# Pool's first-chunk work before the feed-forward stage, and another bank order for part 6

### What is the reference?

```python
def step(S, inp):                       # attention, one token
    qt, kt, vt, bt, gt = inp
    S = S * jnp.exp(gt)[..., None, None]
    for i in range(nh):
        ki, vi, bi = (kt[:, :, i], vt[:, :, i], bt[:, :, i])
        kS = jnp.einsum('bhd,bhde->bhe', ki, S)
        S = S + bi[..., None, None] * (ki[..., None] * (vi - kS)[:, :, None, :])
    o = jnp.einsum('bhd,bhde->bhe', qt, S)
    return (S, o)
...
y = sum((xp[:, i:i + t, :] * w[:, i] for i in range(cs)))   # 4-tap convolution of x @ W
return jax.nn.silu(y)
...
hidden = jnp.einsum('bsd,df->bsf', x, W1) + b1              # feed-forward
imag = w_imag * jnp.sin(theta + hidden * 0.1)
act = jax.nn.relu(hidden + quantum_phase * imag * 0.1)
return jnp.einsum('bsf,fd->bsd', act, W2) + b2
```

### Which lines change?

Pool's functions `squares` and `decays` leave the chunk pipeline for the first chunk of a batch (q = 0) and are called from the code between the batches. The decay table is placed before the root of the second norm. The part 6 tiles and then the squares are placed between that root and the two bias adds of `tail_norm`. TensorE computes the banks of part 6 (n = EARLY - 1) in the order 3, 0, 1, 2 and puts the product of the second norm after bank 0 as its second item. ScalarE follows the order: it writes Pool's products after its second bank, does the first of four key activations after its third, and the other three after copying x2T. The table now waits for av_ps, since it shares memory with the cross attention's keys and values.

```diff
         def place(n, q):
-            return (q + 2) % BANKS if n == 0 else q
+            return (q + {0: 2, EARLY - 1: 1}.get(n, 0)) % BANKS
...
+            def decays(b, q):
+
+                if q > 0:
+                    pool.wait_ge(s["x_v"], 2 * (CH * b + q))
+                else:
+                    pool.wait_ge(s["eseg_a"], 4 * b + 4)
+                    if not first(b):
+                        pool.wait_ge(s["av_ps"], 2 * b)
...
-                    if stage:
-                        squares(q)
+                    if stage and q > 0:
+                        squares(b, q)
                         if c == 1 - SLOTS and mid:
                             mid()
-                        decays(q)
+                        decays(b, q)
...
             def tail_norm(b):
-                norm_root(b, 1)
                 for t in range(TT):
                     pool.wait_ge(s["x2_v"], 2 * b + t + 1)
                     pool.tensor_tensor(x2b[:, t, :], x2[:, t, :], fb2[:], ALU.add).then_inc(s["x2b_p"], 1)
...
+                if more:
+                    decays(b + 1, 0)
+                norm_root(b, 1)
+                if more:
+                    part(b + 1, EARLY - 1)
+                    squares(b + 1, 0)
                 tail_norm(b)
                 if more:
-                    part(b + 1, EARLY - 1)
                     chunks(b + 1, FIRST_STEPS, lambda: norm_root(b, 2))
...
-                for q in order:
+                for at, q in enumerate(order):
...
-                    if mid and q == (0 if banks else 1):
+                    if q == BANKS - 1:
+                        pool_src = src
+                    if n == EARLY - 1:
+                        if at == 1:
+                            taps(b, n, pool_src)
+                        if mid and at == 2:
+                            mid(0)
+                    elif mid and q == (0 if banks else 1):
                         mid()
-                    if q == BANKS - 1:
-                        taps(b, n, late, src)
+                    if n < EARLY - 1 and q == BANKS - 1:
+                        taps(b, n, src)
+                if late:
+                    late()
+                if mid and n == EARLY - 1:
+                    mid(1, 2, 3)
...
-                    if mid and q == (0 if banks else 1):
+                    if mid and q == (0 if banks or n == EARLY - 1 else 1):
                         mid()
```

More of the change, by code:

```diff
@@ L346, in part @@
                 pool.tensor_tensor(o, o, tap[1], ALU.add).then_inc(s["add_p"], 1)
-            def chunks(b, steps, mid=None, more=False):
[L349 to L370, removed]
@@ new lines, in squares @@
+            def squares(b, q):
+                pool.wait_ge(s["norm_ps"], (CH + 1) * b + q + 1)
+                pool.wait_ge(s["silu_a"], 4 * (CH * b + q) + 4)
+                kq = KQ[q % SLOTS]
+                pool.tensor_tensor(SQ, kq, kq, ALU.mult).then_inc(s["sq_p"], 1)
+            def decays(b, q):
[5 more added lines that the diff above has]
+                        pool.wait_ge(s["av_ps"], 2 * b)
+                    one = ones[0:BLK, 0:BLK].unsqueeze(1).to_broadcast([BLK, H, BLK])
+                    pool.tensor_tensor(wt[0:BLK, 0], one, one, ALU.subtract).then_inc(s["wt_p"], 1)
+                es = e_seg[:, H * q:H * q + H, :]
+                pool.tensor_tensor(DD[:, :, 0:L].rearrange("s h (t i) -> s h t i", i=NHH),
+                                   es.unsqueeze(3).to_broadcast([L, H, TOK, NHH]),
+                                   cst["strict"][:].rearrange("s (t i) -> s t i", i=NHH).unsqueeze(1).to_broadcast([L, H, TOK, NHH]),
+                                   ALU.mult).then_inc(s["dd_p"], 1)
+                pool.tensor_tensor(DD[:, :, L:P], es, cst["causal"][:].unsqueeze(1).to_broadcast([L, H, TOK]),
+                                   ALU.mult).then_inc(s["dd_p"], 1)
@@ L483, in _ @@
                 part(0, n)
+            decays(0, 0)
+            squares(0, 0)
             chunks(0, FIRST_STEPS)
@@ L530, in part, with taps @@
                     ins.then_inc(s["raw_a"], 1)
-                    if mid and q == (0 if banks else 1):
-                        mid()
-                    if q == BANKS - 1:
-                        taps(b, n, late, src)
-            def taps(b, n, late, src):
+                    if q == BANKS - 1:
[6 more added lines that the diff above has]
+                    elif mid and q == (0 if banks else 1):
+                        mid()
+                    if n < EARLY - 1 and q == BANKS - 1:
[4 more added lines that the diff above has]
+                    mid(1, 2, 3)
+            def taps(b, n, src):
                 if n > 0 or not first(b):
@@ L540, in taps @@
                 act.wait_ge(s["pad_v"], b + 1)
-                if late and n == EARLY - 1:
-                    late()
                 for j in range(POOL_TILES):
@@ L548, in taps @@
                 ins.then_inc(s["prod_a"], 1)
-                if late and n < EARLY - 1:
-                    late()
             def decays(b):
@@ L570, in stage_kq, with first_keys @@
                       ACT.Silu).then_inc(s["silu_a"], 1)
-            def first_keys(b):
+            def first_keys(b, parts):
                 act.wait_ge(s["yln_v"], 3 * TT * b - TT)
-                stage_kq(b, 0)
+                stage_kq(b, 0, parts)
             def gate_out(b, q):
@@ L838, in between @@
                 tail_values(b)
-                part(b + 1, 6, mid=lambda: first_keys(b + 1), late=lambda: tail_x2(b))
+                part(b + 1, 6, mid=lambda *parts: first_keys(b + 1, parts), late=lambda: tail_x2(b))
                 tail_ffn(b)
```

### What does the profiler show before the change?

How to read it: one execution, slowest core, us unless ns; L and a number is a source line. 1 busy time by engine, 2 the same in 40 slices (tenths; PEclk the granted TensorE clock), 3 DMA queues, 4 the chain that set the end, 5 groups by cost and what they waited for, 6 DMA issues and landing times.

```text
span 4570.3 us, 168690 instructions
## 1 busy us (share of the span) xinstructions
PE 4091.5 (90%) x67616; PEld 3495.5 (76%) x67616; DVE 3349.4 (73%) x9272; ACT 2816.9 (62%) x7622; POOL 2084.0 (46%) x2135
## 2 busy tenths in 40 slices
PE   6988989889898898988989898898988989889896
PEld 5877868778687776877778787787877868778685
DVE  5777677776777777777777876778777687777774
ACT  5666666656566565665666656566665666656664
POOL 3625435254452543535345353453635436354360
PEclk8999989999899998999999888998989989999898
DMA  3011020110201111010110201102011020110200
GB/s 123 6 57 46 31 72 13 57 38 31 73 13 57 37 40 64 13 66 28 40 64 13 74 20 39 64 13 74 20 46 58 13 77 17 48 55 22 68 6 22
DMA packets 40222, 196.56 MB, mean 43 GB/s; under 512 B 5744, under 2 KB 16256, under 8 KB 18816
## 3 DMA queue, kind: packets, MB, share of 16 engines
q1 hardware_dynamic: 39424, 185.50, 12.0%
HBM read 181.29 MB, written 4.19 MB: 41 GB/s over the span
## 4 chain that ended last, share of the span: by engine, by line
PE 70%; issue 11%; POOL 7%; ACT 7%; DVE 4%; SPq 0%; POOLq 0%; DMA 0%; DVEq 0%; ACTq 0%
PE bank L899 15%; PE bank L1076 6%; PE bank L1084 5%; PE bank L983 5%; PE bank L1123 5%; PE bank L1017 4%; PE bank L1105 3%; PE bank L1115 3%; PE bank L935 2%; ACT state_all L547 2%; PE bank L926 2%; PE bank L1096 2%; PE bank L1056 2%; PE bank L1028 2%; PE bank L1059 2%
## 5 line engine op out<-in xcount | busy, mean ns | idle before, releaser
L899 PE MATMUL bank<-xT,w_part 128*128 128x256 f32 x4096 | 1000.0, 402 | 6.5 <-DVE co L1462 3.7
L899 PEld LDWEIGHTS bank<-xT,w_part 128*128 128x128 f32 x4096 | 814.6, 202 | 162.2 <-issue 34.4
L1462 DVE SCALAR_TENSOR_TENSOR co<-bank,conv_w,co 128x253 f32<-128x253 f32 (+2 forms) x2016 | 799.4, 473 | 142.8 <-ACT co L529 142.8
L342 POOL TENSOR_TENSOR state_all<-state_all 128x512 f32<-128x512 f32 x112 | 141.9, 1267 | 963.7 <-ACT state_all L547 963.7
L529 ACT ACTIVATE co<-bank,conv_w 128x256 f32<-128x256 f32 x896 | 369.7, 479 | 253.7 <-PE bank L899 253.4
L614 ACT ACTIVATE desk<-bank 96x256 f16<-96x256 f32 x512 | 193.1, 377 | 343.1 <-PE bank L1017 340.9
L1545 DVE STREAM_TRANSPOSE desk<-desk 96x256 f16<-96x256 f16 x512 | 223.3, 436 | 159.9 <-ACT desk L614 152.5
L410 POOL TENSOR_TENSOR r_and_v<-space,c_ones 32x256 f32<-32x256 f32 x384 | 276.7, 721 | 120.8 <-PE bank L1076 92.7
L1017 PE MATMUL bank<-desk 32*32 32x64 f16 (+1 forms) x15360 | 267.0, 187 | 59.6 <-POOL desk L375 22.4
L380 POOL TENSOR_TENSOR space<-c_eye_b,space 96x256 f32<-96x256 f32 x128 | 92.8, 725 | 484.5 <-DVE space L1553 484.5
L1017 PEld LDWEIGHTS bank<-desk 32*32 32x32 f16 x15360 | 191.8, 93 | 143.8 <-issue 111.4
(11 more groups left out here) (247 smaller groups left out, 10204.7 us busy)
## 6 DMA issues: line engine op xcount, KB each, us to landing
w_part<-in_w_parts SPq DMA_DIRECT2D x160, 1024.0 KB, 4.9
xT<-in_xT SPq DMA_DIRECT2D x16, 256.0 KB, 5.0
x_tok<-in_x SPq DMA_DIRECT2D x16, 256.0 KB, 2.7
out_x<-x SPq DMA_DIRECT2D x16, 256.0 KB, 2.8
ctx_sb<-in_ctx SPq DMA_DIRECT2D x16, 77.0 KB
w_o<-in_w_o SPq DMA_DIRECT2D x1, 1024.0 KB, 4.9
xwq<-in_xwq SPq DMA_DIRECT2D x1, 512.0 KB, 6.1
xwk<-in_xwk SPq DMA_DIRECT2D x1, 512.0 KB, 6.2
```

What stands on the lines that cost most here:

```text
L899: ins = MM(bank[GATE_BANKS[q] if n == EARLY else 4 + q][:, T * j:T * j + T], w_part[e][:, k, o:o + DH], xT[:, k, :], start=(k == 0), stop= ...
L1462: v.scalar_tensor_tensor(o, src[:, j, 0:T - late_by], conv_w[:, tile, k:k + 1], o, ALU.mult, ALU.add).then_inc(s["tap_v"], 1)
```

### How fast was the old version?

| | |
|---|---|
| median of 3 | 4577.61 us (4566.8 to 4597.56) |
| profiled execution, its own time | 4572.15 us |
| its span | 4570.3 us |
| mean granted TensorE clock | 0.913 |
| busy: PE, DVE, ACT, POOL | 90%, 73%, 62%, 46% |
| chain that ended last | PE 70%, issue 11%, POOL 7%, ACT 7%, DVE 4% |

### Did it help?

Run time went down by 0.52%.

The changed kernel takes 4544.15 us, the median of 8 runs (4537.51 to 4551.22). The kernel before took 4567.07 us beside it (8 runs). The ratio is 0.9948, with a 95% interval of 0.9929 to 0.9966: 23 us faster, half a per cent, where 59 us were forecast. (The forecast time of 4519 us was counted from the first median of the kernel before, 4577.61 us of 3 runs; measured beside the changed kernel it is 10.5 us lower.)

What follows compares the result with a forecast made beforehand. Between batches a chain that changes hands was taken as the bound, VectorE's in the feed-forward stage. 4.1 + 1.0 - 1.2 = 3.9 us a batch, times 15, gave 59 us, so 4519 us; 8 in 10 between 4485 and 4560 us.

Steps and rivals of the forecast that it cites:

- The gain, 4.1 + 1.0 us from VectorE: Feed-forward stage, per batch: second sine argument and two activations get back 4.1 us, the fraction ahead an estimated 1.0 us.
- The first fraction stays slow: VectorE's feed-forward stage: no gain on the first fraction, since Pool's squares and two bias adds will fall beside it.
- TensorE waits 1.2 us: Start of part 6: ScalarE still reads bank 3, now first, so second norm and feed-forward stage start 1.2 us later.
- ScalarE's key activations move without adding to the chain: Between batches: ScalarE's key activations change place at no cost to the chain; no term in the sum.
- TensorE has nearly 5 us of idle time to give there: Feed-forward stage: TensorE's idle time of nearly 5 us lets most of the 59 us saving arrive.

### Why was the prediction wrong in size?

The sum was 4.1 + 1.0 - 1.2 = 3.9 us saved in each of 15 batch changes, 59 us in all. Measured were 23 us. The range of 4485 to 4560 us held the time, the direction was right, and so was the size of VectorE's gain; what was set against it was too small. The main cause: the bank order 3, 0, 1, 2 of part 6, sized at 1.2 us a batch change, costs 2.3 us. With part 6 in the order 0, 3, 1, 2 and all else as changed, the kernel took 4509.3 us, 35 us less, where 18 us had been allowed for. A smaller loss, the slow norm scaling, wasn't in the sum at all: with it removed alone the kernel took 4535.3 us, 9 us less. With both removed it took 4502.37 us, 65 us less than the kernel before. The two misses, 17 and 9 us, are 26 of the 36 us that were lacking. The other 10 us have no cause of their own: 5 us are the difference between the batch changes' 28 us and the medians' 23 us, and the runs of one kernel spread over 14 us and more.

- **The gain, 4.1 + 1.0 us from VectorE: right in size.** The second sine argument went from 2.27 to 0.69 us, two activations from 3.44 to 0.88 us, and the fraction ahead of them from 1.45 to 0.43 us: 5.2 us. TensorE's wait for the first activation fell from 54.5 to 2.3 us, from 3.5 us to none in each batch change. From the start of the feed-forward product to the second half of the dot products a batch change takes 5.1 us less. With the decay table moved alone, the activations fell as far, TensorE's second feed-forward product started 2.6 us earlier, and the kernel took 24 us less.
- **"The first fraction stays slow", beside squares and bias adds: half right.** Its sine argument took 1.64 us before and takes 1.10 us beside Pool's bias adds in 10 of the 15 batch changes; in the other 5, where the feed-forward product was slow and VectorE late, it takes 0.69 us, with Pool idle. This part of the gain wasn't in the sum.
- **"TensorE waits 1.2 us" for bank 3: the wait is right, its price is the step that failed.** The wait measured 1.22 us in each batch change, but 7 of 15 had a stretch at a lowered clock right behind it (16 matmuls took 5.41 us in place of 3.72 us) and 5 more had one in the feed-forward product; the kernel before had none in either place. With the bank order 0, 3, 1, 2 none had one in part 6 and 2 had one in the product. So the price is 1.3 us of waiting and 1.0 us of clock, 35 us of the kernel.
- **No term for the norm: missed.** Pool's part 6 adds were moved from a place beside VectorE's fractions to a place beside the norm's scaling, which took 2.63 us in place of 0.74 us. This delays x2's transposes by 1.9 us, but only 0.6 us a batch change (9 us of the kernel) are left of it at the gate's projections, behind the feed-forward stage. With the scaling quick again 0.9 of the 1.9 us go to ScalarE, which copies the transposes late in any case, and most of the rest to Pool's squares, which then fall beside VectorE's first fractions. The forecast asked what the squares and bias adds land on, and didn't ask it of the part 6 adds.
- **"ScalarE's key activations move without adding to the chain": right in the changed kernel,** where the product waits 0.69 us for ScalarE (0.85 us before). Once the norm is quick again the wait is 1.6 us, so this is the next limit.
- **"TensorE has nearly 5 us of idle time to give there": near.** Between the two feed-forward products, which had 6.0 us between them before, there are 1.9 us now, and nothing waits for VectorE there: 4.1 us were given.

The Trainium skill, page "SBUF — State Buffer", section "SBUF: two separate sides", says that VectorE and GpSimd share a pair of ports as an exclusive lock, which concerns VectorE's two-port modes and its operations with two SBUF inputs. The trace agrees as to which operations pay: the single-source scaling (2.63 against 0.74 us) and the two-input sine argument (2.27 against 0.69 us) slow down beside Pool, and the taps, with one SBUF tensor and one in PSUM, don't (0.47 us each with and without Pool). Whether the scaling runs in a two-port mode no row shows.

### What carries over to other kernels?

When work is moved off one engine's slow stretch, list what runs on the neighbour engine at its new place, with operand kinds: it is the operations with both tensors in SBUF, and the single-source SBUF ones, that pay. When an order of banks is changed, look at which bank the reader is still in when the writer begins; the kernel that began with the free bank and took the wanted bank second was 58 us faster than the kernel before, where the one that began with the wanted bank was 23 us faster. Price a new gap on TensorE by what follows it as well as by its length. Split a compound change: here one moved call was worth 24 us, as much as all of it, and the rest was worth 35 us more only after one bank had changed place. And when one operation is shown as an example of fifteen, look at the fifteen: 10 of them had a first sine argument of 1.10 us and 5 one of 0.69 us.

### What did the runs show of the hardware?

A wait of 1.2 us on TensorE was followed in 7 of 15 cases by projections at a mean granted clock of 0.68 over 5.4 us. Ahead of the wait stand 64 small matmuls (77 rows by 32 columns of weights, 1.95 us), behind it 128x256 matmuls without a gap. The 0.68 is a mean: the windows view of the 5.41 us of part 6 shows a stretch at 0.50, which is 1.2 GHz, and then 1.00, which is 2.4 GHz.

```profile
1740.20:1743.50 3.30, 3.30 (x9) 2.58 (x9) 0.77 (x3) 0.63 (x2) 3.22 (x4) 0.50 0.23 94
1743.60:1745.10 1.50, 1.50 (x8) 1.32 (x8) 0.00 (x0) 0.76 (x2) 1.50 (x3) 1.00 0.00 0
```

The Trainium skill, page "TensorE: Matmul & The Clock Gate", section "What's actually happening", says that the clock has only these two levels; the trace agrees, as the mean of 0.68 comes from a stretch at 0.50 with full speed before and behind it.

With Pool's adds held back, the same wait brought slow projections in 6 of 15. In the four kernels without the wait (the kernel before, the decay table alone, and the two with the bank order 0, 3, 1, 2) there were none in 60, with the same small matmuls ahead.

Which batch changes are hit goes by when they fall. In a trace the clock changes level only at evenly spaced times. In the two kernels with the wait, 12 of the 30 batch changes have such a time 1.24 to 1.65 us after the cross attention's last product, which there is up to 0.4 us behind the start of part 6, and all 12 were hit; of the other 18 one was, with its time at 1.20 us. In the four kernels without the wait 23 of 60 have such a time in the same place, and none was hit. So it takes both the wait and the moment. This is counted in one trace of each kernel.
